# Attention output product in three rounded products instead of one full-precision product

## What was changed

The Wo product becomes three products of fp32r operands: high part of the attention tile times high part of Wo, high times low, and low times high. Wo is split once, near the start: ScalarE copies it into the rounded type (`wo_hi`), VectorE subtracts (`wo_lo`). For each tile ScalarE's copy out of PSUM now rounds (`attT_hi`), and VectorE reads the same PSUM bank to make `attT_lo`, at most three events behind `tt` or ahead of the next unit on that bank. That bank is free for the next unit after both. The rest of the diff makes room for the tensors.

```diff
@@ plan @@
+LOW_BEHIND = 3
...
             step("channel_scales")
+            step("wo_parts")
         attn_a(b, HA, HA + 1)
...
+        low = []
         for e in softmax_events():
+            if low and (low[0][0] == 0 or (e[0] == "unit" and e[1] in SINGLES)):
+                step("att_low", b, low.pop(0)[1])
+            for x in low:
+                x[0] -= 1
+            if e[0:2] == ("unit", "tt"):
+                low.append([LOW_BEHIND, e[2]])
...
@@ SBUF @@
-        sb("signs_rest", [P, 2 * KT * D - NKST])
+        wo_lo = sb("wo_lo", [P, KT, D], F32R)
+        attT_lo = sb("attT_lo", [P, D], F32R)
...
-        wo = sb("wo", [P, KT, D])
+        wo_hi = sb("wo_hi", [P, KT, D], F32R)
...
@@ scalar @@
+                if e[0] == "wo_parts":
+                    eng.wait_ge(wo_loaded, 16)
+                    eng.activation(wo_hi[:, :, :], wo_raw[:, :, :], ACT.Copy).then_inc(wo_rounded, 1)
...
                         eng.wait_ge(filled, unit_of["wo", b, qt - 1]["k"] + 1)
-                    eng.activation(attT, bank[:, 0, :], ACT.Copy).then_inc(act_took, 1)
+                    eng.activation(attT_hi[:, :], bank[:, 0, :], ACT.Copy).then_inc(act_took, 1)
...
@@ tensor @@
                 if u["before"]:
                     eng.wait_ge(*took_at(u["before"]))
+                    if u["before"]["kind"] == "tt":
+
+                        b0, qt0 = u["before"]["args"]
+                        eng.wait_ge(att_low, b0 * NT + qt0 + 1)
...
                     eng.wait_ge(*took_at(unit_of["tt", b, qt]))
+                    if (b, qt) == (0, 0):
+                        eng.wait_ge(wo_ready, 1)
                     for kt in range(KT):
-                        mm = eng.matmul(bank[:, 0, :], attT[:, kt * P:(kt + 1) * P], wo[:, kt, :],
-                                        start=(kt == 0), stop=(kt == KT - 1))
+                        eng.matmul(bank[:, 0, :], attT_hi[:, kt * P:(kt + 1) * P], wo_hi[:, kt, :],
+                                   start=(kt == 0), stop=False)
+                    for kt in range(KT):
+                        eng.matmul(bank[:, 0, :], attT_hi[:, kt * P:(kt + 1) * P], wo_lo[:, kt, :],
+                                   start=False, stop=False)
+                    eng.wait_ge(att_low, b * NT + qt + 1)
+                    for kt in range(KT):
+                        mm = eng.matmul(bank[:, 0, :], attT_lo[:, kt * P:(kt + 1) * P], wo_hi[:, kt, :],
+                                        start=False, stop=(kt == KT - 1))
...
@@ vector @@
+                elif e[0] == "wo_parts":
+                    eng.wait_ge(wo_rounded, 1)
+                    eng.tensor_tensor(wo_lo[:, :, :], wo_raw[:, :, :], wo_hi[:, :, :].bitcast(F32), ALU.subtract
+                                      ).then_inc(wo_ready, 1)
+                elif e[0] == "att_low":
+                    _, b, qt = e
+                    eng.wait_ge(*took_at(unit_of["tt", b, qt]))
+                    eng.tensor_tensor(attT_lo[:, :], single[:, 0, :], attT_hi[:, :].bitcast(F32), ALU.subtract
+                                      ).then_inc(att_low, 1)
```

More of the change, by code:

```diff
@@ L307, in build @@
         x = sb("x", [P, NT, D])
+        with nc.sbuf_tensor("before_att", [P, 2 * T + CH], F32):
+            with nc.sbuf_tensor("attT_hi", [P, D], F32R) as attT_hi:
+                pass
         xnT = sb("xnT", [P, KT, T])
+        with nc.sbuf_tensor("wo_raw", [P, KT, D], F32) as wo_raw:
+            pass
         h_split = sb("h_split", [P, 2, KT, CH], F32R)
@@ L326, in build @@
         with nc.sbuf_tensor("signs", [P, 2, KT, D], F32) as signs:
-            pass
+            with nc.sbuf_tensor("ones1", [1, P], F32) as ones1:
+                with nc.sbuf_tensor("negtri", [P, P], BF16) as negtri:
+                    with nc.sbuf_tensor("negtriT", [P, P], BF16) as negtriT:
+                        pass
         kst_all = sb("kst_all", [P, NKST], F32R)
         assert NKST <= 2 * KT * D
-        sb("signs_rest", [P, 2 * KT * D - NKST])
+        wo_lo = sb("wo_lo", [P, KT, D], F32R)
+        attT_lo = sb("attT_lo", [P, D], F32R)
         qs_words = qs[:, :, :, :].bitcast(F32)
@@ L349, in build @@
         alpham = sb("alpham", [HA, 3])
-        ones1 = sb("ones1", [1, P])
         ident = sb("ident", [P, P])
-        negtri = sb("negtri", [P, P], BF16)
-        negtriT = sb("negtriT", [P, P], BF16)
         place = sb("place", [P, HP + P], BF16)
@@ L432, in build @@
         otS = xnT[:, 0:2, CH:T]
-        attT = xnT[:, 2, CH:T]
         att = xnT[:, 3, CH:T]
@@ L447, in build @@
         big_loaded = sem("big_loaded")
+        wo_loaded = sem("wo_loaded")
+        wo_rounded = sem("wo_rounded")
+        wo_ready = sem("wo_ready")
+        att_low = sem("att_low")
         wq_loaded = sem("wq_loaded")
@@ L611, in _ @@
                           ).then_inc(big_loaded, 16)
-            eng.dma_start(wo[:, :, :], wo_in.rearrange("(k p) n -> p k n", p=P)).then_inc(big_loaded, 16)
+            eng.dma_start(wo_raw[:, :, :], wo_in.rearrange("(k p) n -> p k n", p=P)).then_inc(wo_loaded, 16)
             eng.dma_start(ramp[:, :], ramp_in).then_inc(big_loaded, 16)
@@ L669, in pad_weights @@
             def pad_weights():
-                eng.wait_ge(big_loaded, 16 * 3)
+                eng.wait_ge(big_loaded, 16 * 2)
                 for j in range(2):
```

## The program it belongs to

```python
def _L0_attn_b_ref(hidden_states, Wqkv, Wo):
    ...
    qkv = hidden_states @ Wqkv
    ...
    scores = jnp.where(causal[None, None], scores + alibi[None], NEG_INF)
    probs = jax.nn.softmax(scores, axis=-1)
    attn = jnp.einsum('bhqk,bkd->bqhd', probs, v).reshape(B, S, H)
    return attn @ Wo                       # (1024 x 512) @ (512 x 512) per sequence
...
x = x + _L0_attn_a_ref(_layernorm(x), ...)
x = x + _L0_ffn_ref(_layernorm(x), ...)
x = x + _L0_attn_b_ref(_layernorm(x), L0_attn_b_Wqkv, L0_attn_b_Wo)
x = x + _L0_ffn_ref(_layernorm(x), ...)
```

## The kernel as it stood

| what | value |
|---|---|
| time, median of 3 (lowest to highest) | 924.55 us (924.53 to 928.93) |
| the profiled execution: its time, its span | 925.43 us, 923.7 us |
| busy: PE, DVE, ACT | 842.8 us (91%), 600.9 us (65%), 456.5 us (49%) |
| chain that ended last: PE, DVE, issue | 69%, 17%, 7% |
| of that chain: row maxima on DVE, L1303 (two groups of 5% each) | 10% |
| of that chain: Wo product, PE L1076 | 6% |
| Wo product, PE L1076, 128 matmul records | 59.1 us busy, mean 605 ns |
| sign-weight product in fp32r, PE L983, 256 records | 70.5 us busy, mean 419 ns |
| a 128x1024 copy on ACT, L774 | mean 1022 ns |
| a 128x512 addition of PSUM and SBUF on DVE, L1332 | median 692 ns |

### Profiler output for the unedited kernel

The page is one execution under the profiler, slowest core; times in us unless marked ns, Lnnn a source line. Parts: engine busy times, 40 slices in busy tenths (PEclk is TensorE's granted clock), DMA queues, the critical chain, the costliest instruction groups (busy, mean ns, idle before and its releaser), DMA issues.

```text
span 923.7 us, 13609 instructions
## 1 busy us (share of the span) xinstructions
PE 842.8 (91%) x5535; PEld 452.1 (49%) x5535; DVE 600.9 (65%) x886; ACT 456.5 (49%) x564; POOL 116.8 (13%) x166
## 2 busy tenths in 40 slices
PE   3999998899999999999888898888999999999956
PEld 3766854444444444444566684445434444445334
DVE  5443545599899987942365345639989988895024
ACT  2544142145566577577523524213467466757812
POOL 5431121100000002002405112020000000200020
PEclk9999999999999999999999999999999999999977
DMA  8000139450060000020020003973304200000001
GB/s 282 1 1 1 24 37 109 39 62 11 3 70 3 1 2 1 2 92 1 1 92 1 1 1 46 92 68 39 36 3 49 22 3 2 1 2 25 23 1 45
DMA packets 27592, 29.93 MB, mean 32 GB/s; under 512 B 2165, under 2 KB 21633, under 8 KB 27466
## 3 DMA queue, kind: packets, MB, share of 16 engines
q1 hardware_dynamic: 27488, 29.04, 21.0%
q10 hardware_dynamic: 42, 0.02, 0.0%
HBM read 8.61 MB, written 4.19 MB: 14 GB/s over the span
## 4 chain that ended last, share of the span: by engine, by line
PE 69%; DVE 17%; issue 7%; ACT 3%; POOL 2%; DMA 1%; ACTq 0%; DVEq 0%; POOLq 0%
PE aux L898 14%; PE pair L1050 9%; PE pair L1017 8%; PE aux L1076 6%; PE pair L945 6%; PE pair L983 6%; DVE mx L1303 5%; PE aux L884 5%; DVE nmx L1303 5%; PE pair L992 3%; PE pair L936 3%; DVE st L1207 2%; PE aux L1066 2%; DVE xn L1170 1%; POOL x L688 1%
## 5 line engine op out<-in xcount | busy, mean ns | idle before, releaser
L848 ACT ACTIVATE pb<-pair 128x1024 f32<-128x1024 f32 x288 | 284.1, 1027 | 170.6 <-PE pair L1050 110.2
L1303 DVE TENSOR_REDUCE mx<-pair 128x2 f32<-128x1024 f32 (+3 forms) x216 | 245.9, 1181 | 22.9 <-PE pair L1017 15.6
L898 PE MATMUL aux<-pb,vb 128*32 128x512 f32 x1152 | 151.0, 603 | 0.0
L1017 PE MATMUL pair<-kst_all,qs 64*128 64x512 f32 (+3 forms) x768 | 140.0, 406 | 9.5 <-DVE nmx L1303 6.6
L1050 PE MATMUL pair<-qs,kst_all 64*128 64x512 f32 x576 | 128.3, 465 | 2.0 <-DVE mx L1303 1.6
L1017 PEld LDWEIGHTS pair<-kst_all,qs 64*128 64x128 f32 x768 | 68.0, 191 | 75.8 <-DVE mx L1303 23.8
L1303 DVE TENSOR_REDUCE nmx<-pair 128x2 f32<-128x768 f32 (+3 forms) x88 | 92.7, 1120 | 1.2 <-PE pair L1028 1.0
L1050 PEld LDWEIGHTS pair<-qs,kst_all 64*128 64x128 f32 x576 | 51.8, 184 | 83.3 <-DVE mx L1303 29.8
L682 POOL TENSOR_TENSOR rstd<-ve,neghalf 128x4 f32<-128x4 f32 x16 | 16.4, 1028 | 585.4 <-DVE ve L1157 585.4
L945 PE MATMUL pair<-work,xnT 128*128 128x512 f32 (+1 forms) x192 | 70.3, 507 | 5.1 <-DVE work L1216 4.8
L983 PE MATMUL pair<-wT,h_split 128*128 128x512 f32 x256 | 70.5, 419 | 2.8 <-ACT h_split L811 2.8
(11 more groups left out here) (150 smaller groups left out, 869.4 us busy)
## 6 DMA issues: line engine op xcount, KB each, us to landing
qs<-qT_hi SPq DMA_DIRECT2D x32, 256.0 KB, 10.0
x<-in_L_attn_a_x_dram SPq DMA_DIRECT2D x8, 512.0 KB, 4.1
qs<-narrow SPq DMA_DIRECT2D x24, 128.0 KB, 5.8
qs<-q_early SPq DMA_DIRECT2D x8, 256.0 KB, 13.1
qs<-h_split SPq DMA_DIRECT2D x8, 256.0 KB, 9.1
out_dram<-xn SPq DMA_DIRECT2D x4, 512.0 KB, 3.6
out_dram<-work SPq DMA_DIRECT2D x4, 512.0 KB, 3.8
signs<-in_L_ffn_weight_dram SPq DMA_DIRECT2D x1, 1024.0 KB, 6.8
```

The source lines that it names most:

```text
L848: eng.activation(pb[:, n % NPB, :, :], bank[:, :, :], ACT.Exp).then_inc(act_took, 1)
L898: mm = eng.matmul(aux[0][j * QR:(j + 1) * QR, :], vb[:, kt, :], pb[:, exp_index[u["k"]] % NPB, i, :], start=(kt == 0), stop=(kt == qt), ti ...
L1017: mm = eng.matmul(bank[:, i, a * w:(a + 1) * w], qs[mine, qt // 2 % NQS, g + a, qt % 2 * P:(qt % 2 + 1) * P], kst[qt // 2][mine, c * CH:c ...
L1303: eng.tensor_reduce(o, bank[:, :, 0:n * w].rearrange("p j (a w) -> p j a w", a=n), AX.X, ALU.max, negate=True).then_inc(dve_took, 1)
```

## Measured

New time over old: 1.0227, so slower.

The changed kernel took 947.62 us (median of 4 runs, 943.8 to 949.38) against 926.02 us before: ratio 1.0227, 95% interval 1.0191 to 1.0263. The change makes it slower by about 21.6 us. The execution profiled was the quickest of its runs, with a span of 942.1 us.

A forecast was written before the change was run, and what follows sets the result against it. TensorE was taken to set the pace most of the time, VectorE's maxima in short pieces. 924.5 - 9.1 (product) + 2.8 (subtractions) + 0.7 (end) + 0.5 (split of Wo) = 919.4 us, between 914.5 and 925.0.

The forecast's parts named there:

- the wait for the low part is otherwise hidden: Ahead of the Wo products, except at the second sequence's end: TensorE's queued units cover the wait, so no time was added.
- the end of the second sequence: Last turned tile: the subtraction comes between its copy and the product, which otherwise follow directly; 0.7 us added.
- The product's saving: Wo product on TensorE: twelve rounded passes at 3.06 us replace 3.63 us; 0.57 us less per tile, 9.1 us in all.
- split of Wo: Splitting Wo once: 2.0 us on ScalarE and 2.8 us on VectorE while TensorE has queued work; 0.5 us on the path.
- The subtractions' cost: VectorE, every tile: 0.69 us each, 11.0 us in all, paid only where maxima set the pace; a quarter, 2.8 us.
- The named way to a slower kernel: VectorE limits each sequence's first five or six tiles, so TensorE's gain becomes waiting and subtractions are paid: 934 us; slower, chance 0.11.

## Afterwards

### Why the prediction was wrong

It forecast 919.4 us, 5 us faster; the kernel took 947.62 us, 21.6 us slower. The main cause is that TensorE waits, ahead of the products of the late tiles (5 to 7 of the eight of a sequence), for VectorE's subtraction that makes the low part. With no wait of TensorE for that subtraction, and the subtractions and rounded passes kept, the kernel took 925.88 us: the wait is worth 21.7 us.

**The step that failed: "the wait for the low part is otherwise hidden, since the product comes several units behind the turn."** TensorE's distance from turn to product was counted; the length of VectorE's queue in the same time was not. At tile 5 TensorE is through with what lies between 0.7 us after ScalarE's copy of the turned tile, while VectorE needs 3.3 us from the end of that copy to come to the subtraction, for maxima and routing steps that stand ahead of it. At tile 7 of the first sequence the subtraction stands behind four scalings for the next sequence, which wait for a copy of ScalarE, and nothing longer than the copy of the turned tile lies between turn and product: in the kernel before, the product began 0.1 us behind that copy. The forecast reckoned with such a place only at the end of the second sequence. The profile after has idle times of 3.38, 2.42, 3.47, 3.38 and 1.46 us ahead of five products, 14.1 us in all, where before there were 0.17 and 0.78. With the subtraction placed directly behind the turn the kernel took 933.62 us, so that its place is worth 14.0 us, net of what the new place costs. The Trainium skill, "PSUM — Partial Sum Buffer", section "Engine vs sequencer instructions", says that VectorE's queue is strictly first in, first out; the trace agrees, with the copy done at 369.18 us and the subtraction begun at 372.51.

The wait holds back all twelve passes, although only the last four need the low part, because the product writes into the bank that the subtraction reads. The run without the wait took away both conditions at once. A product in another bank, whose first eight passes could start ahead of the subtraction, was not tried.

**Work beside each other became work behind each other.** In the kernel before, the product (3.63 us) ran while VectorE worked off its queue. With the wait, TensorE first idles until the queue is worked off, then multiplies while VectorE runs dry: VectorE was idle for 3.59 us ahead of the next addition at tile 5. So the wait costs nearly its whole length. The share of busy time doesn't show this: from the copy of tile 5 to the addition of tile 7, VectorE was busy for only 33.5 of 67.3 us in the kernel before.

**The clock was not in the sum.** Around four of these five waits the granted clock fell to 1.2 GHz for a while (0.53 from 374.4 to 377.8 us, 0.50 from 443 to 449 us), and the passes of that time were those of the product. At the fifth, at the very end, it had fallen as the wait began. The five late products took 4.58, 4.56, 5.46, 4.59 and 5.46 us, 24.7 us, against 5 x 3.0 us at full speed. With no wait the same five took 16.6 us, and only the very last of them (4.57 us) met the low clock. So about 8 us go with the wait, more than the 6.0 us that rounded passes saved where there was neither wait nor subtraction. The Trainium skill, "TensorE: Matmul & The Clock Gate", section "What's actually happening", says that the array's clock goes by how busy it has lately been, at one of two levels; these stretches agree, the last one too, as two idle pieces of 0.79 and 0.90 us stood shortly ahead of it. One idle piece doesn't settle it, though: with full-precision passes behind the same wait, a product behind 3.51 us of idleness ran at the full clock, in 3.67 us. How the 21.7 us divide between idle time and clock was read from single executions, not isolated by a run: against the kernel before, the late pieces have 13.2 us more idle time and 5.5 us longer products, of 19.0 us in all.

**The product's saving was right in size, as far as the runs tell.** Twelve passes were forecast at 3.06 us, in place of 3.63. A whole product takes 3.0 us at full clock (216.38 to 219.32 us of the chain after). With neither wait nor subtractions the kernel took 919.83 us, 6.0 us below the kernel before (2.6 us more or less), where 9.1 less 0.5 for the split of Wo had been summed. With the full product put back behind the wait it took 955.63 us, 8.0 us more than the changed one.

**The subtractions' cost was put too low**: 6.0 us (925.88 against 919.83 us) instead of 2.8, where the runs leave some 3 us either way. The forecast took the part of the softmax time in which maxima hold the chain, a quarter, for the chance that VectorE's time is paid. But VectorE was busy for 155.5 of 174.3 us from the copy of tile 0 to that of tile 5 in the kernel before, so that between pieces where TensorE leads there was little room to catch up. That this is the reason is argued, not shown.

**The split of Wo and the end.** The split took 1.91 us on ScalarE and 2.29 us on VectorE, and the first copy of a turned tile came at 195.5 us against 200.5 before: nothing is seen of it. That it came earlier is no gain of the change; it came at 199.9 to 202.0 us in the four further kernels, with the same program up to there, and the execution before had more stretches at low clock in that time. At the very end the subtraction came between copy and product with 0.70 us, as forecast, but the three groups of passes ran at 1.2 GHz and took 5.47 us.

**The named way to a slower kernel was another one.** It had VectorE as the limit of the first tiles, with 934 us. From the copy of tile 0 to that of tile 5 the profile after was 1.3 us quicker; the loss was at tiles 5 to 7, behind maxima and routing steps at tile 5 and behind work for the next sequence at tiles 6 and 7 of the first.

What stays open: the work between the sequences took 6.3 us longer in the profile after (208.3 against 202.0 us, mean clock 0.94 against 0.97). With the full product behind the same wait it was 205.2 us, without the wait 204.0, without wait and subtractions 204.0, with the subtraction directly behind the turn 201.9. Whether a part of it follows from tile 7's late product isn't shown: kernels without that wait differ among themselves by 2 us, and no run isolates it.

### What to carry to other kernels

A new operation on a second engine is priced twice: its own time, and the length of that engine's queue at the moment when a third engine wants the result. So read from the trace, for each place, when the producing engine will come to it, and put the consumer's product where that queue is short. A place directly behind the turn gave 14.0 us back here, but it made VectorE idle for ScalarE's copy; a bank of its own for the product, so that only the passes with the low part wait, was not tried. When TensorE is nearly full, idle pieces can cost more than their length, as what follows them may run at half the clock: here 13.2 us of added idle time came with 5.5 us of longer products.

### What the runs showed of the hardware that was not expected

- The granted clock of TensorE fell to 1.2 GHz around single idle pieces of 2.4 to 3.5 us in an otherwise full stretch. But the product behind 2.54 us of idleness, in the kernel with the subtraction directly behind the turn, ran at full clock (1.17 us for its first four passes, against 1.84 us behind 2.42 us of idleness in the changed kernel), and so did the one behind 3.51 us of idleness in the kernel with the full product (3.67 us for eight passes, against 5.37 behind 3.44 us). So whether a wait of this length costs clock differs from case to case.
- Four passes of 128x512 with rounded operands inside a product took 0.91 us at full clock and 1.71 us at 1.2 GHz, from one start to the next: a little less than twice as long. Eight full-precision passes took 5.37 us in place of 3.70 where the clock was low for part of them.
